# Attention and mixture-of-experts tower: grouped probability products, eight exponential buffers, redistributed FFN steps

**Trace summary.** One profiled execution on the slowest core, in us unless ns is written; L12 is line 12 of the kernel. 1 busy time (PEld: TensorE's weight loads), 2 busy tenths in 40 slices (PEclk: granted clock), 3 DMA queues, 4 the chain that ended last, 5 costly groups with the idle time before them and its releaser, 6 DMA issues.

```text
span 1617.3 us, 28553 instructions
## 1 busy us (share of the span) xinstructions
PE 1375.5 (85%) x9640; PEld 1163.8 (72%) x9640; DVE 800.8 (50%) x2361; ACT 837.7 (52%) x1736; POOL 134.3 (8%) x309
## 2 busy tenths in 40 slices
PE   5874788989898988989898888989899888989789
PEld 3462568686877778686887778686887768686789
DVE  6665625473455535373455634374465634374311
ACT  3544454647464654637455563737455563737322
POOL 7420001000100001000100001000100001000000
PEclk8897888999999998999999998999999999999889
DMA  5530000000000000000000000000000000000000
GB/s 130 133 128 2 1 12 12 2 6 12 7 12 6 3 17 12 2 6 12 7 12 7 2 18 3 11 6 12 7 11 7 2 18 2 12 6 8 10 1 11
DMA packets 25470, 27.69 MB, mean 17 GB/s; under 512 B 3537, under 2 KB 22898, under 8 KB 25173
## 3 DMA queue, kind: packets, MB, share of 16 engines
q1 hardware_dynamic: 23206, 22.64, 4.9%
q0 software_dynamic: 1568, 2.36, 0.7%
q10 hardware_dynamic: 526, 0.54, 0.1%
HBM read 18.44 MB, written 6.68 MB: 16 GB/s over the span
## 4 chain that ended last, share of the span: by engine, by line
PE 50%; DVE 19%; issue 16%; ACT 7%; POOL 2%; DVEq 0%; DMA 0%; POOLq 0%; ACTq 0%; SPq 0%; PEldq 0%
PE mlp_bank L1449 11%; PE ring L1390 6%; PE ctx_bank L1405 6%; PE ring L1368 4%; PE ring L1352 4%; DVE mx L1116 4%; PE ring L1431 3%; PE ring L1435 2%; PE ring L1434 2%; PE ring L1432 2%; PE ring L1433 2%; ACT keep_prob L941 2%; DVE keep_st L1041 2%; DVE y L1060 1%; ACT L873 1%
## 5 line engine op out<-in xcount | busy, mean ns | idle before, releaser
L959 ACT ACTIVATE gel<-ring,keep_b 128x256 f32<-128x256 f32 x480 | 201.6, 471 | 401.7 <-PE ring L1435 401.3
L1449 PE MATMUL mlp_bank<-keep_w,gel 128*128 128x192 f32 x1920 | 360.2, 333 | 0.0
L1449 PEld LDWEIGHTS mlp_bank<-keep_w,gel 128*128 128x128 f32 x1920 | 324.4, 196 | 0.0
L1116 DVE TENSOR_REDUCE mx<-ring 128x2 f32<-128x512 f32 x384 | 240.8, 683 | 74.2 <-PE ring L1368 73.6
L941 ACT ACTIVATE keep_prob<-ring 128x512 f32<-128x512 f32 x384 | 204.2, 600 | 38.4 <-PE ctx_bank L1405 25.8
L1431 PE MATMUL ring<-xh,keep_w_h 128*128 128x256 f32 x480 | 162.2, 338 | 11.2 <-DVE xcl L1093 10.2
L1368 PE MATMUL ring<-kT,qT 128*128 128x256 f32 x768 | 136.4, 312 | 36.3 <-DVE qT L1109 15.5
L1368 PEld LDWEIGHTS ring<-kT,qT 128*128 128x128 f32 x768 | 109.2, 201 | 68.1 <-issue 31.1
L1390 PE MATMUL ring<-qT,kT 128*128 128x512 f32 x384 | 138.7, 442 | 8.6 <-ACT keep_prob L941 4.2
L1405 PE MATMUL ctx_bank<-keep_prob,v 128*32 128x256 f32 x1536 | 122.7, 391 | 24.6 <-ACT cT L947 19.3
L1435 PE MATMUL ring<-xcl,keep_w_c 128*128 128x256 f32 x480 | 137.9, 287 | 0.0
(11 more groups left out here) (225 smaller groups left out, 2207.4 us busy)
## 6 DMA issues: line engine op xcount, KB each, us to landing
h<-h_tokens SPq DMA_DIRECT2D x8, 384.0 KB, 3.4
keep_prob<-h_tokens SPq DMA_DIRECT2D x8, 384.0 KB, 3.4
out<-x SPq DMA_DIRECT2D x16, 192.0 KB, 2.0
keep_w<-in_w SPq DMA_DIRECT2D x1, 2880.0 KB, 10.0
h_tokens<-keep_hout SPq DMA_DIRECT2D x14, 192.0 KB, 2.1
raw<-in_w SPq DMA_DIRECT2D x5, 384.0 KB, 3.1
rawc<-in_w SPq DMA_DIRECT2D x10, 192.0 KB, 4.2
qT<-msT SPq DMA_DIRECT2D x64, 12.0 KB
```

The costliest lines, as they stand in the source:

```text
L959: ins = act.activation(gel[:, c % NGEL, q], slot(i, name)[:, q * N:(q + 1) * N], ACT.Gelu, bias=keep["b1"][:, m:m + 1])
L1116: dve.tensor_reduce(mx[:, n // HP, n % 2, n % HP // 2 * 2:n % HP // 2 * 2 + 2], slot(i, name)[:, :].rearrange("p (g n) -> p g n", g=2), AX ...
L1449: mm = pe.matmul(o[:, k * E:(k + 1) * E], gel[:, c % NGEL, q, k * P:(k + 1) * P], keep["w2"][:, e, m * E:(m + 1) * E], start=False, stop=( ...
```

**Old kernel.**

| | before |
|---|---|
| median of 3 runs | 1618.23 us |
| profiled execution, device time | 1619.4 us |
| its span | 1617.3 us |
| TensorE matmul busy | 1375.5 us (85%) |
| TensorE weight load busy | 1163.8 us (72%) |
| VectorE busy | 800.8 us (50%) |
| ScalarE busy | 837.7 us (52%) |
| ScalarE idle ahead of exponentials, released by TensorE's ctx_bank products | 25.8 us |
| TensorE idle, released by ScalarE's cT copies (all lines of ctx_bank products) | 29.0 us |
| mean of one probability product matmul (256 columns, 32 wide) | 391 ns |
| granted clock over the span, as a share of full speed | 0.946 |

**Computes.**

```python
h = _L0_tok_ref(x, ...)                       # (16, 256, 192)
h = h + attn(_layernorm(h))                   # layer a = 0
h = h + ffn(_layernorm(h))                    # has the attention of layer a = 1 inside

def attention_part(x):                        # the same form in both layers
    scores = jnp.einsum('bshd,bthd->bhst', q, k) / jnp.sqrt(jnp.float32(D))
    attn = jax.nn.softmax(scores, axis=-1)
    return jnp.einsum('bhst,bthd->bshd', attn, v)

def ffn(x):                                   # E = 192, HID = 768, NEXP = 4, TOPK = 2
    x = x + ctx @ out_w.T + out_b
    x = x + jax.nn.gelu(x @ mlp_w1 + mlp_b1, approximate=False) @ mlp_w2 + mlp_b2
    xm = _ln(x, ln2_g, ln2_b)
    logits = xm @ gate_w.T + gate_b
    topv, topi = jax.lax.top_k(logits, TOPK)
    comb = jnp.einsum('bnk,bnke->bne', jax.nn.softmax(topv, axis=-1), one_hot(topi))
    for e in range(NEXP):
        he = jax.nn.gelu(xm @ exp_w1[e] + exp_b1[e], approximate=False)
        moe_out = moe_out + comb[..., e:e + 1] * (he @ exp_w2[e] + exp_b2[e])
    return x + moe_out
```

**Patch.** The product steps of probabilities and v are issued in pairs (steps 0 and 1, 2 and 3, 4 and 5), and there are eight buffers of exponentials instead of four. Two groups of heads share ctx_bank, in its two halves, and ScalarE copies both at once after the eleventh exponential; the third group is copied alone. The gate's weights are padded with zeros to 128 columns. The FFN steps are given other points: of 30 tiles, 11 instead of 8 lie at "end", "chain1" and "chain2" together, none instead of two at "both", three instead of five at "parts" of layer 0. In the first block twelve dummy matmuls of 512 columns are put in (WARM), and the loads of constants are issued later, among the stores of the tokens.

```diff
-NPROB = 4
+WARM = {("x2T", 0): 5, ("x0T", 1, 0): 7}
+NPROB, NKEPT = 8, 4
...
@@ -259,6 +260,19 @@
 
         @block.sync
         def _(sp):
+            def constants():
+
...
+                    sp.dma_start(dst, src).then_inc(const_in, 16)
+
             sp.dma_start(idx2[:, :], a["idx2"]).then_inc(idx2_in, 16)
             sp.dma_start(idx1[:, :], a["idx1"]).then_inc(idx1_in, 16)
...
-            sp.wait_ge(const_in, 16 * 11)
             hd = const["h"][0:B * N, :].rearrange("(b half p) e -> half p b e", half=2, p=P)
             for step in h_steps:
...
+                if step == ("h", 0, 3, 1):
+                    constants()
+            sp.wait_ge(const_in, 16 * 11)
 
         @block.scalar
...
+                    pe.matmul(o, ident[:, :], rhs, start=True, stop=True)
+
+            rhs = ident[:, :].unsqueeze(1).to_broadcast([P, 4, P])
             for step in steps:
                 kind, n = step[0], order[step]
                 o = bank[n % 8]
                 if n >= 8:
                     needs(steps[n - 8])
+                keep_busy(o[:, :].rearrange("p (k n) -> p k n", k=4), WARM.get(step, 0))
                 if kind == "x2T":
                     pe.wait_ge(gathered2, 16 * J2)
                     for k in range(4):
...
+PV_AT = {3: (0, 1), 5: (2, 3), 7: (4, 5)}
+COPY_AT = 10
...
 BESIDE = [
-    ("start", 0, 2), ("parts", 0, 6), ("heads0", 0, 3), ("ready", 0, 1), ("max0", 0, 0), ("max0", 0, 0),
-    ("max0", 0, 3), ("max0", 0, 0), ("max0", 0, 2), ("max0", 0, 0), ("heads1", 0, 2), ("next", 0, 2),
-    ("both", 0, 3), ("mid", 0, 2), ("end", 0, 4), ("start", 1, 0), ("chain1", 1, 4), ("chain2", 1, 3),
-    ("parts", 1, 2), ("heads0", 1, 0), ("ready", 1, 0), ("max0", 1, 0), ("max0", 1, 0), ("max0", 1, 0),
-    ("max0", 1, 1), ("max0", 1, 0), ("max0", 1, 0), ("heads1", 1, 0), ("next", 1, 1), ("both", 1, 0),
-    ("mid", 1, 3), ("end", 1, 1), ("proj", 1, 2), ("over", 1, REST),
+    ("start", 0, 2), ("parts", 0, 3), ("heads0", 0, 6), ("ready", 0, 1), ("max0", 0, 1), ("max0", 0, 0),
+    ("max0", 0, 3), ("max0", 0, 0), ("max0", 0, 2), ("max0", 0, 0), ("heads1", 0, 1), ("next", 0, 2),
+    ("both", 0, 0), ("mid", 0, 3), ("end", 0, 6), ("start", 1, 0), ("chain1", 1, 4), ("chain2", 1, 4),
+    ("parts", 1, 2), ("heads0", 1, 1), ("ready", 1, 0), ("max0", 1, 0), ("max0", 1, 0), ("max0", 1, 1),
+    ("max0", 1, 0), ("max0", 1, 0), ("max0", 1, 0), ("heads1", 1, 0), ("next", 1, 0), ("both", 1, 0),
+    ("mid", 1, 2), ("end", 1, 1), ("proj", 1, 2), ("over", 1, REST),
 ]
...
+        more_prob = sb("more_prob", [P, NPROB - NKEPT, 2, N])
+        prob = lambda n: keep["prob"][:, n] if n < NKEPT else more_prob[:, n - NKEPT]
...
-                act.activation(prob[:, n % NPROB], slot(i, name)[:, :].rearrange("p (g n) -> p g n", g=2), ACT.Exp,
+                act.activation(prob(n % NPROB), slot(i, name)[:, :].rearrange("p (g n) -> p g n", g=2), ACT.Exp,
                                scale=float(D) ** -0.5).then_inc(read_sem(i, name), 1)
 
-            def context(i, a, b, g):
-                n = 3 * (2 * a + b) + g
-                act.wait_ge(*at(i, "pv_done", 2 * n + 1))
-                act.copy(cT[:, g * N:(g + 1) * N], ctx_bank[:, 0:N])\
-                   .then_inc(S["cbank_read"], 1)
+            def context(i, a, b, part):
+                act.wait_ge(*at(i, "pv_done", 6 * (2 * a + b) + (3, 5)[part]))
+                g0, g1 = ((0, 2), (2, 3))[part]
...
                         for n in range(12):
                             exp(i, a, b, n)
-                            if n in (5, 9):
-                                context(i, a, b, n // 4 - 1)
+                            if n == COPY_AT:
+                                context(i, a, b, 0)
...
-                        context(i, a, b, 2)
+                        context(i, a, b, 1)
...
             def pv(i, a, b, w):
 
                 g, kb = w // 2, w % 2
-                n = 3 * (2 * a + b) + g
+                n, c0 = 2 * (2 * a + b), g % 2 * N
                 if w == 0:
                     pe.wait_ge(*read(i, ("v", a, b)))
-                if kb == 0:
-                    pe.wait_ge(*at(i, "cbank_read", n - 1))
+                if w in (0, 4):
+                    pe.wait_ge(*at(i, "cbank_read", n - 1 + w // 4))
                 for k in range(2):
                     pe.wait_ge(*read(i, ("score", a, b, 2 * w + k)))
                 for j in range(4):
-                    mm = pe.matmul(ctx_bank[32 * j:32 * j + 32, 0:N],
-                                   v[:, b, kb, 4 * g + j, :], prob[:, (2 * w + j // 2) % NPROB, j % 2, :],
+                    mm = pe.matmul(ctx_bank[32 * j:32 * j + 32, c0:c0 + N],
+                                   v[:, b, kb, 4 * g + j, :], prob((2 * w + j // 2) % NPROB)[:, j % 2, :],
                                    start=(kb == 0), stop=(kb == 1))
                 mm.then_inc(S["pv_done"], 1)
...
                     pe.wait_ge(*read(i, ("split", 3, b)))
                 wait_room(pe, i, name)
                 for blk in range(NBLK):
-                    mm = tokens_by(slot(i, name)[:, blk * NEXP:(blk + 1) * NEXP], xparts[1], blk, keep["gw_h"][:, :],
+                    mm = tokens_by(slot(i, name)[:, blk * NEXP:blk * NEXP + P], xparts[1], blk, keep["gw_h"][:, :],
                                    keep["gw_l"][:, :], keep["gw_c"][:, :], keep["gw_c"][:, :])
...
                         if AFTER <= m < HP + AFTER:
                             score(i, a, 0, m - AFTER)
-                        if m >= AFTER + LATER:
-                            pv(i, a, 0, m - AFTER - LATER)
+                        for w in PV_AT.get(m - AFTER, ()):
+                            pv(i, a, 0, w)
                         if m == NEG_AT:
                             negmax(i, a, 1)
...
                     for m in range(HP + LATER):
                         if m < HP:
                             score(i, a, 1, m)
-                        if m >= LATER:
-                            pv(i, a, 1, m - LATER)
+                        for w in PV_AT.get(m, ()):
+                            pv(i, a, 1, w)
...
+        "wq_b": ([P, 2, 3 * E], F32R), "gb": ([P, NEXP], F32), "gw_h": ([P, P], F32R), "gw_l": ([P, P], F32R), "gw_c": ([P, P], F32R),
```

More of the change, by code:

```diff
@@ L200, in prepare_and_tokenize @@
             pieces.append(("tail", a["wqkv"][l, P:E, :], keep["wq_c"][:, l, :], None, 3 * E))
-        pieces.append(("wide", a["gate_wT"][0:P, :], keep["gw_h"][:, :], keep["gw_l"][:, :], NEXP))
-        pieces.append(("tail", a["gate_wT"][P:E, :], keep["gw_c"][:, :], None, NEXP))
+        pieces.append(("wide", a["gate_wT"][0:P, :], keep["gw_h"][:, 0:NEXP], keep["gw_l"][:, 0:NEXP], NEXP))
+        pieces.append(("tail", a["gate_wT"][P:E, :], keep["gw_c"][:, 0:NEXP], None, NEXP))
         for e in range(NMLP):
@@ L261, in _ @@
         def _(sp):
+            def constants():
+                for dst, src in ((keep["b1"][:, :], a["b1"]), (keep["gb"][:, :], a["gate_b"].partition_broadcast(P)),
+                                 (keep["ln_g1"][:, :], a["g1"].partition_broadcast(P)),
+                                 (keep["ln_b1"][:, :], a["be1"].partition_broadcast(P)),
+                                 (keep["ln_g3"][:, :], a["g3"].partition_broadcast(P)),
+                                 (keep["ln_b3"][:, :], a["be3"].partition_broadcast(P)),
+                                 (keep["ln_g4"][:, :], a["g4"].partition_broadcast(P)),
+                                 (keep["ln_b4"][:, :], a["be4"].partition_broadcast(P)),
+                                 (keep["ow_a"][:, :], a["owT"][0:P, :]), (keep["ow_c"][0:E2, :], a["owT"][P:E, :]),
+                                 (keep["tri"][:, :, :], a["tri"].partition_broadcast(P))):
+                    sp.dma_start(dst, src).then_inc(const_in, 16)
             sp.dma_start(idx2[:, :], a["idx2"]).then_inc(idx2_in, 16)
@@ L372, in needs, with keep_busy @@
                 pe.wait_ge(*read(step))
+            def keep_busy(o, times):
+                for _ in range(times):
+                    pe.matmul(o, ident[:, :], rhs, start=True, stop=True)
+            rhs = ident[:, :].unsqueeze(1).to_broadcast([P, 4, P])
             for step in steps:
@@ L437, in _ @@
             dve.memset(y2T[:, :, :, :], 0.0)
+            for part in "hlc":
+                dve.memset(keep["gw_" + part][:, NEXP:].bitcast(F32), 0.0)
             for t in wf_all:
@@ L645, in tower @@
         v = sb("v", [P, 2, 2, H, 2 * D])
-        prob = keep["prob"]
+        more_prob = sb("more_prob", [P, NPROB - NKEPT, 2, N])
+        prob = lambda n: keep["prob"][:, n] if n < NKEPT else more_prob[:, n - NKEPT]
         cT = sb("cT", [P, 3 * N])
@@ L654, in tower @@
         mv4, yn4, hv4, tn4 = sb("mv4", [P, NBLK, 2]), *(sb(name, [P, NBLK]) for name in ("yn4", "hv4", "tn4"))
-        spare = prob[:, :, :, :].rearrange("p a b n -> p (a b n)")
+        spare = keep["prob"][:, :, :, :].rearrange("p a b n -> p (a b n)")
         fresh = first_pair(keep)
```

(20 more changed lines are left out.)

**Estimate beforehand.** TensorE was taken to bound the kernel almost everywhere (85% busy). The terms gave 1618 - 20 - 7 - 9 - 1 = 1581 us, set to 1584 for losses to tiles in new places; range 1562 to 1612 us.

**After the run.** Change in run time: -3.0%.

The kernel after takes 1569.07 us (median of four runs, 1563.09 to 1573.8), the kernel before 1618.03 us: a ratio of 0.9697, 95% interval [0.9659, 0.9736], so 49 us less.

The account below looks back on a forecast made before the run.

Parts of the forecast that it names:

- three large terms of the sum: Savings forecast for the whole kernel: 20 us idle time between the layers, about 7 us clock, 9 us product steps.
- The hole between the layers: TensorE's 2.90 us idle after the last tile between the layers closes with three more tiles; 20 us over seven iterations.
- The clock: Behind the hole the granted clock averages 0.72 over 6 us, costing 1.7 us; most comes back, about 7 us in all.
- The wider gate costs next to nothing: At the gate matmuls, widening costs next to nothing; no term in the sum.
- The product steps: In the attentions, each merged pair saves one 0.18 us turn between tile shapes: 17 us at most, half counted, 9 us.
- The eight buffers take ScalarE's waits away but not TensorE's work: In the attentions, eight buffers remove ScalarE's waits but leave TensorE's work; no term in the sum.
- TensorE's idle time behind the copies of ctx_bank: In the attentions, the wait for the copy of ctx_bank only moves; no term in the sum.
- The start: At the kernel's start, the change gives back a microsecond or two; 1 us in the sum.
- The strongest way to the other side: Between the layers, the expert sum at "end" delays norms 5 us or more, hole and slow clock stay: 1644 us; slower 0.09.

**Why the prediction was right, and where its terms were wrong.**

The direction held and the time lay in the range: 1584 us were forecast, between 1562 and 1612, and 1569 us were measured. All three large terms of the sum were off: the idle time between the layers was put too high, the clock and the products too low. That they came out within 15 us together is in part luck.

The main cause is in two parts, about equal in size: the changes to the products, and the new plan of the FFN steps. With the changes to the products alone (pairs of steps, eight buffers, one doubled copy) the kernel took 1596.3 us against 1621.1, 25 us less. With the old plan put back into the kernel after it took 1594.5 us against 1569.1, 25 us more; the new plan alone, in the kernel before, gave 17 us (1604.3 against 1621.1), where the clock still falls behind the narrow gate in all seven iterations with an FFN. The plan works mostly through TensorE's clock: with the old plan the time at half clock was 179 us instead of 143, which costs between 13 us (at 0.35 us for 1 us at half clock, as the times and clocks of one kernel's runs go together) and 18 us (at one half), and TensorE was idle 1.2 us more in each of seven iterations, 8 us. Over the whole change the time at half clock fell from about 183 to 143 us, 14 to 20 us of the 49; the four stages of scores and products in an iteration, one for each layer and image, are 2.1 us shorter together, 17 us in eight iterations; what is left, 12 to 18 us, is idle time outside these stages and the start.

**The hole between the layers: the place was right, the size of the gain in idle time was too large.** The forecast was that three more tiles, 7.4 us of work, close TensorE's 2.9 us hole in the stretch between the layers, that the stretch grows by 5 us, and that this gives back 20 us. The hole went from 2.90 to 0.26 us and the stretch from 24.1 to 28.8 us, as said. But an iteration lost only 1.5 us of idle time, not 2.9, so 10 us in seven iterations: the steps put into image 0's attention made TensorE wait 1.4 us more for VectorE's row maxima, and the tile taken from image 1's preparation in layer 1 left 1.3 us open there. The premise that failed is that the tiles come from places where TensorE is the limit: these two places were not.

**The clock: mis-sized, by a factor of two to three.** The forecast counted only the slow clock behind the hole, "most of" 1.7 us in each of seven iterations, and wrote 7 us where that would be up to 12. In the kernel before the clock fell behind the hole in four of the seven, 4 x 1.7 = 7 us, so the 7 fits this place, but not by the forecast's own working. It gave nothing for the rest of the iteration. Per iteration the half-clock time fell by 6.7 us (12.4 to 5.7), of which 2.3 lay behind the hole and 4.5 behind image 0's maxima, at the k and q transposes and the gate. By the prices above the fall from 183 to 143 us is worth 14 to 20 us. The Trainium skill (TensorE: Matmul & The Clock Gate, Terms) puts the penalty of a throttled time at that time x (1 - K/N), K/N being the share of clock pulses let through, so at one half here. The traces agree where TensorE is busy throughout: the stretch from image 1's k transposes over the gate to the first score held 3.4 us at half clock with the narrow gate and none with the wide one, and took 10.25 us against 8.60, 1.65 us for 3.4. Over whole runs the price was smaller, 0.35 us for 1 us.

**"The wider gate costs next to nothing": true, and it may have hidden a gain.** It was left out of the sum. With the gate narrow again the kernel took 1575.3 us against 1569.1, though the intervals of the two overlap; and with the old plan, the wide gate and the new start together gave only 2 us (1594.5 against 1596.3). What is shown is the place: the clock fell right behind the gate's twenty matmuls of 4 columns, with TensorE busy almost without a pause before, in 23 of the 28 iterations traced with a narrow gate, and in none of 28 with the wide one. In twelve of the 23 the 53 matmuls ahead of the gate start as they do in the kernel after, to 0.04 us, so the width is what differs. How much of it the total gets depends on where the clock falls instead.

**The product steps: mis-sized, by half.** The forecast took 0.18 us for each turn between tile shapes, 17 us at most, and counted half of it, 9 us, since ScalarE sets the pace in image 1; it gave nothing for the buffers and the doubled copy. A pair saves 0.14 us of TensorE's time directly (1.00 us against 1.14). Over eight iterations the score stages gave 17 us, and 23 us where they alone were changed. Two steps failed. ScalarE did not set the pace of image 1 by itself: with the steps issued singly again, and buffers and copy kept, image 1's stages grew by 0.39 and 0.25 us (image 0's by 0.67 and 0.60), and ScalarE's own chain went from 6.56 to 6.95 us, since it waits in part for TensorE's scores and products; before, with two copies in it, it took 7.09. And about 7 us came with the buffers and the doubled copy. With the steps issued singly, 15 us were lost in the stages; yet the kernel was only 5 us slower, 1574.0 us, and its runs spent 30 us less at half clock.

**The eight buffers take ScalarE's waits away but not TensorE's work: held.** ScalarE's wait on the products ahead of its exponentials, 25.8 us, is no longer among its waits, and the wait for scores rose from 10.3 to 36.7 us. TensorE's idle time behind the copies of ctx_bank hardly changed, as forecast (29.0 us before, 25.8 us after).

**The start: as said, as far as it is shown.** A microsecond or two was forecast. Two kernels with the new products and the old plan, one with the wide gate and the new start and one without, took 1594.5 and 1596.3 us, and the first transposes of layer 1 began at 163.2 and 164.7 us in them (160.5 us in the kernel after, 165.5 us in the kernel before). No run took the dummy matmuls or the later loads of constants away alone, so their shares stay open.

**The strongest way to the other side, 1644 us, did not come.** On that path the adding up of an expert's output at "end" holds up VectorE's norms by 5 us and the tiles don't cover it. VectorE does wait 4.2 us for it, and the stretch is 4.7 us longer, but the eleven tiles keep TensorE busy through it.

**What to carry to other kernels.**

Add up half-clock time over the whole iteration before sizing a change of plan, not only behind the hole that is looked at; here it was half or more of the plan's worth. A plan moves work: look at what opens where the work came from. A stretch without a pause can still stand ahead of a fall of the clock: here it held the gate's twenty matmuls of 4 columns, and padding them to 128 cost no time. And when an experiment's total and its stages disagree, compare the granted clocks of its runs: here 30 us less at half clock hid most of a loss of 15 us.

**What the runs showed of the hardware.**

- Behind twenty matmuls of 4 moving columns, one every 0.11 us, the granted clock fell from 1.00 to 0.50 (2.4 to 1.2 GHz) for 3.4 us, though TensorE had hardly paused; with the same twenty at 128 columns, also one every 0.11 us, it did not (seven of seven iterations against none of seven).
- Two executions of one kernel, the one after, differ by 11 us and in their granted clock: 1563.1 us at 0.960, 1573.8 us at 0.948. Over the 52 runs on record here, about the mean of each kernel, 1 us more at half clock went with 0.35 us more of time; in a stretch where TensorE was busy throughout it cost 0.48 us (1.65 for 3.4).
- A kernel whose score stages were 15 us longer at full clock ran only 5 us longer and had less time at half clock: in five of its seven iterations with an FFN one drop of 3.4 us was left. Slow clock did not follow every hole of 2.7 to 3.2 us: it did in four of seven iterations before, and in three of seven with the old plan in the kernel after. No run here shows how to choose where it falls.
